# Cross-attention and FFN on one core: the first step rearranged, and the FFN groups issued one unit ahead

### Which function is being tuned?

```python
x = x + xattn(layernorm(x), ctx, Wq, bq, Wk, bk, Wv, bv, Wo, bo)
x = x + ffn(layernorm(x), W1, b1, W2, b2)

# xattn: x (4, 1024, 256), ctx (4, 77, 256); 16 query heads of 16, one key head and one value head
q = (xn @ Wq + bq).reshape(B, S, 16, 16).transpose(0, 2, 1, 3)
k, v = ctx @ Wk + bk, ctx @ Wv + bv
p = softmax(einsum('bhqd,bkd->bhqk', q, k) / sqrt(16))
o = einsum('bhqk,bkd->bhqd', p, v) ...  @ Wo + bo
# ffn
h = relu(x2n @ W1 + b1)           # 256 -> 1024
y = h @ W2 + b2                   # 1024 -> 256
```

### What was edited?

In step 0 the product of the first value bank is issued within units 5 and 6 into spare PSUM, two of the units' transposes get a PSUM buffer of their own, Wo is issued ahead of the next queries, the statistics of the next block stand behind the units, and the first scores of step 1 move into step 1. In all other steps the FFN groups 0 and 1 stand ahead of unit 0, and group k+2 behind unit k. ScalarE takes the hidden group ahead of the exponential. An FFN group or the first queries may start on the high part of the rows before the low part is made. The rows of a block are laid out with four neighbours to a partition, the context is loaded from ScalarE's queue, and the first scores stand ahead of the value projection's second part.

```diff
-    x_blk = x.rearrange("b (c t p) d -> (b c) p t d", t=NT, p=P)
+    x_blk = x.rearrange("b (c p t) d -> (b c) p t d", t=NT, p=P)
...
# TensorE
             def ffn_in(i, k, ffn_before=True):
-                if k == 1 and ffn_before:
-                    eng.wait_ge(out_done, 2 * i)
+                if k < 2 and ffn_before:
+                    eng.wait_ge(out_done, 2 * i - 1 + k)
                 if k >= 2:
                     eng.wait_ge(hf_done, 8 * i + k - 1)
-                    if k == 0 and b == HI:
-                        eng.wait_ge(x2nT_lo, 2 * i + c + 1)
+                for b in (HI, LO):
+                    for c in range(KC):
+                        if k == 0:
+                            eng.wait_ge((x2nT_hi, x2nT_lo)[b], 2 * i + c + 1)
+                        for a in ((HI, LO) if b == HI else (HI,)):
+                            last = nc.tensor.matmul(g_ps[:, k % 2, :], w1[:, a, c, k * P:(k + 1) * P], x2nT[:, b, c, :],
+                                                    start=(a == b == c == 0), stop=(b == LO and c == KC - 1))
...
+            def first_step():
+                for k in range(UNITS):
+                    eng.wait_ge(sub_done, k + 1)
+                    if k == 1:
+                        eng.wait_ge(v_made, 2)
+                    if k >= 2:
+                        eng.wait_ge(e_done, k if k > 4 else k - 1)
+                    transpose_unit(k, True)
+                    if k in FIRST_VALUES:
+                        eng.wait_ge(v_ready, 1)
+                        eng.wait_ge(e_done, NT)
+                        last = values_product(0, FIRST_VALUES.index(k), True)
+                last.then_inc(pv_ps, 1)
+                for g in range(1, VB):
+                    if g == 2:
+                        eng.wait_ge(e_done, UNITS)
+                    values_product(g, 0, True)
+                    values_product(g, 1, True).then_inc(pv_ps, 1)
+                transpose_rows(xn, xn_done, xnT_ps, 1)
+                keep_warm_weights()
+                eng.wait_ge(w_lo_pool, 1)
+                output_half(0, 0, True)
+                output_half(0, 1, True)
+                eng.wait_ge(xnT_lo, 4)
+                queries()
+                keep_warm(WARM_ROWS, t_ps[:, 1, :])
+                transpose_rows(xn2, xn2_done, x2nT_ps, 0)
...
-            def step(i, ffn, more, ffn_before=True):
-                if ffn and not ffn_before:
+            def step(i, more, second=False):
+                if second:
                     eng.wait_ge(w_lo_pool, 1 + len(pieces))
+                ffn_in(i - 1, 0, not second)
+                ffn_in(i - 1, 1, not second)
+                if second:
+                    scores_0(i)
+                    scores_1(i)
                 for k in range(UNITS):
-                    if ffn:
-                        ffn_in(i - 1, k, ffn_before)
-                    transpose_unit(i, k, ffn)
+                    eng.wait_ge(sub_done, 8 * i + k + 1)
+                    if k >= 1:
+                        eng.wait_ge(e_done, 8 * i + k)
+                    transpose_unit(k)
+                    if k + 2 < UNITS:
+                        ffn_in(i - 1, k + 2)
...
# ScalarE
+            def step(i, more):
+                for k in range(UNITS):
+                    hidden(i - 1, k)
+                    exponential(i, k)
...
# VectorE
+            def first_step():
+                for k in range(UNITS):
+                    if k > 0:
+                        maximum(0, k)
+                    if k >= 2:
+                        eng.wait_ge(subT_ps, k - 1)
+                    if k > 0:
+                        minus_maximum(0, k)
+                eng.wait_ge(x_loaded, 32)
+                stats(0, x_sb, 1, range(NT))
+                eng.wait_ge(stats_done[0], 8)
+                moments(0, 1)
+                normed(0, xn, x_sb, xn_done, 1)
+                for g in range(VB):
+                    attention(0, g, True)
+                att_low(0, 0)
+                att_low(0, 1)
+                rows_low(xnT, xnT_hi, xnT_lo, 1)
+                for tp in range(2):
+                    residual(0, tp, block_out(tp, True))
+                residual_moments(0)
+                query_low(1, (0,))
+                normed(1, xn2, x2, xn2_done, 0)
+                rows_low(x2nT, x2nT_hi, x2nT_lo, 0)
+                query_low(1, (1, 2, 3))
+                maximum(1, 0)
+                minus_maximum(1, 0)
...
# setup, TensorE: queries(True) waits for the high rows first
+            eng.wait_ge(w_hi, 1)
+            queries(True)
```

More of the change, by code:

```diff
@@ L56 @@
 POOL_HIDDEN = (2, 5)
-STAT_UNITS_0, STAT_UNITS = (2, 2, 3, 3), (1, 1, 2, 2)
+STAT_UNITS = (1, 1, 2, 2)
 X2B_UNITS = (0, 1, 2, 3)
-WARM_CTX, WARM_NORM, WARM_SCORES, WARM_ROWS, WARM_ROWS2 = 9, 6, 5, 2, 16
+WARM_CTX, WARM_ATT, WARM_ROWS = 9, 6, 5
+FIRST_VALUES = (5, 6)
+FIRST_SPARE = (1, 3)
 PASSES = ((HI, HI), (LO, HI), (HI, LO))
 def xattn_ffn(nc, x, ctx, Wq, bq, Wk, bk, Wv, bv, Wo, bo, W1, b1, W2, b2, out):
-    x_blk = x.rearrange("b (c t p) d -> (b c) p t d", t=NT, p=P)
-    out_blk = out.rearrange("b (c t p) d -> (b c) p t d", t=NT, p=P)
+    x_blk = x.rearrange("b (c p t) d -> (b c) p t d", t=NT, p=P)
+    out_blk = out.rearrange("b (c p t) d -> (b c) p t d", t=NT, p=P)
     stack = ExitStack()
@@ L152, in xattn_ffn, with subT @@
         g_ps = stack.enter_context(nc.psum_tensor("g_ps", [P, 2, 512], F32))
-        def subT(ffn, k):
-            ps = t_ps if ffn or k % 2 == 0 else g_ps
+        def subT(first, k):
+            ps = g_ps if first and k in FIRST_SPARE else t_ps
             return ps[:, :, :].rearrange("p a b -> p (a b)")[:, 0:PW]
@@ L212, in pair_rows, with block_out, values_out @@
             return slice(row, row + 2 * DH), slice(den, den + 2 * DH)
-        def block_out(ffn, more, tp):
-            if ffn and more:
+        def block_out(tp, first=False, more=True):
+            if first:
+                return (g_ps, s_ps[:, 0:2, :])[tp][:, :, 0:D]
+            if more:
                 return t_ps[:, tp, :].rearrange("p (t d) -> p t d", d=D)
-            return (t_ps, s_ps[:, 2:4, :] if ffn else g_ps)[tp][:, :, 0:D]
-        def values_bank(g):
-            return 3 - g
+            return (t_ps, s_ps[:, 2:4, :])[tp][:, :, 0:D]
+        def values_out(g, first=False):
+            return g_ps[:, g, :] if first and g < 2 else s_ps[:, 3 - g, :]
         def query_bank(m):
@@ L290, in transpose_rows, with queries @@
                             tr.then_inc(done, 1)
-            def queries():
+            def queries(first=False):
                 for m in range(KC):
-                    mm3(s_ps[:, query_bank(m), :], lambda a, c: wq[:, a, c, m * P:(m + 1) * P],
-                        lambda b, c: xnT[:, b, c, :], range(KC)).then_inc(q_ps, 1)
+                    for b in (HI, LO):
+                        for c in range(KC):
+                            if first and m == 0:
+                                eng.wait_ge((xnT_hi, xnT_lo)[b], c + 1)
+                            for a in ((HI, LO) if b == HI else (HI,)):
+                                if first and m == 0 and a == LO and c == 0:
+                                    eng.wait_ge(w_lo, 1)
+                                last = nc.tensor.matmul(s_ps[:, query_bank(m), :], wq[:, a, c, m * P:(m + 1) * P],
+                                                        xnT[:, b, c, :], start=(a == b == c == 0),
+                                                        stop=(b == LO and c == KC - 1))
+                    last.then_inc(q_ps, 1)
             def scores(u):
@@ L307, in ffn_in @@
             def ffn_in(i, k, ffn_before=True):
-                if k == 1 and ffn_before:
-                    eng.wait_ge(out_done, 2 * i)
+                if k < 2 and ffn_before:
+                    eng.wait_ge(out_done, 2 * i - 1 + k)
                 if k >= 2:
                     eng.wait_ge(hf_done, 8 * i + k - 1)
-                def rows(b, c):
-                    if k == 0 and b == HI:
-                        eng.wait_ge(x2nT_lo, 2 * i + c + 1)
-                    return x2nT[:, b, c, :]
-                mm3(g_ps[:, k % 2, :], lambda a, c: w1[:, a, c, k * P:(k + 1) * P],
-                    rows, range(KC)).then_inc(h_ps, 1)
+                for b in (HI, LO):
+                    for c in range(KC):
+                        if k == 0:
+                            eng.wait_ge((x2nT_hi, x2nT_lo)[b], 2 * i + c + 1)
+                        for a in ((HI, LO) if b == HI else (HI,)):
+                            last = nc.tensor.matmul(g_ps[:, k % 2, :], w1[:, a, c, k * P:(k + 1) * P], x2nT[:, b, c, :],
+                                                    start=(a == b == c == 0), stop=(b == LO and c == KC - 1))
+                last.then_inc(h_ps, 1)
             def ffn_out(t, out=None, waits=None):
@@ L341, in ffn_out_part, with output_half @@
                 return last
-            def output_half(i, c, ffn):
+            def output_half(i, c, first):
```

(178 more changed lines are left out.)

30 lines of the change are left out of this document (3 added, 27 removed).

### What does the profiler show before the change?

One profiled execution on the slowest core, in us unless ns is written; L12 is line 12 of the kernel. 1 busy time (PEld: TensorE's weight loads), 2 busy tenths in 40 slices (PEclk: granted clock), 3 DMA queues, 4 the chain that ended last, 5 costly groups with the idle time before them and its releaser, 6 DMA issues.

```text
span 400.9 us, 7045 instructions
## 1 busy us (share of the span) xinstructions
PE 387.5 (97%) x2514; PEld 314.6 (78%) x2514; DVE 290.8 (73%) x567; ACT 233.8 (58%) x400; POOL 160.7 (40%) x170
## 2 busy tenths in 40 slices
PE   7878889999999999999999999999999999999997
PEld 7754678679984998769985898859985799849787
DVE  4797988498965897498965898578974987636541
ACT  3658726774469346783368545793367744692460
POOL 3753028621384026720386024830286213830210
PEclk9999999999999999999999999999999999999999
DMA  4900010000200010000200002000200000000101
GB/s 123 300 6 2 2 52 2 1 2 28 79 0 2 28 53 26 0 0 26 78 0 0 26 4 74 0 0 26 78 0 0 0 26 26 2 0 2 52 2 52
DMA packets 13303, 11.85 MB, mean 30 GB/s; under 512 B 2739, under 2 KB 13031, under 8 KB 13287
## 3 DMA queue, kind: packets, MB, share of 16 engines
q1 hardware_dynamic: 12743, 11.60, 9.1%
q10 hardware_dynamic: 544, 0.03, 0.1%
HBM read 7.44 MB, written 4.19 MB: 29 GB/s over the span
## 4 chain that ended last, share of the span: by engine, by line
PE 84%; DVE 7%; ACT 5%; SPq 2%; DMA 1%; issue 1%; DVEq 0%
PE g_ps L279 40%; PE s_ps L386 11%; PE t_ps L364 8%; PE s_ps L301 8%; PE s_ps L279 7%; PE t_ps L279 5%; PE t_ps L287 3%; ACT rden L558 2%; DVE s_sub L684 2%; DVE qT L657 1%; DMA wo_raw<-in_L_xattn_Wo_dram 1%; ACT rden L563 1%; DVE smax L680 1%; SPq L236 1%; DVE st L624 1%
## 5 line engine op out<-in xcount | busy, mean ns | idle before, releaser
L279 PE MATMUL g_ps<-x2nT,w 128*128 128x512 f32 x384 | 98.8, 394 | 0.8 <-DVE x2nT L650 0.8
L826 POOL TENSOR_TENSOR hT<-h_f,hT 128x512 fp32r<-128x512 f32 x56 | 72.1, 1287 | 56.1 <-ACT h_f L535 55.0
L544 ACT ACTIVATE pT<-t_ps 128x640 f32<-128x640 f32 x60 | 42.4, 706 | 69.3 <-PE t_ps L364 68.8
L279 PEld LDWEIGHTS g_ps<-w,hT 128*128 128x128 f32 x648 | 76.0, 188 | 6.2 <-issue 5.7
L279 PEld LDWEIGHTS g_ps<-x2nT,w 128*128 128x128 f32 x384 | 68.6, 188 | 13.6 <-ACT h_f L535 1.4
L279 PE MATMUL g_ps<-w,hT 128*128 128x256 f32 x648 | 78.2, 278 | 0.0
L680 DVE TENSOR_REDUCE smax<-s_ps 128x8 f32<-128x616 f32 x64 | 50.9, 795 | 22.3 <-PE s_ps L301 21.5
L386 PE MATMUL s_ps<-pT,v_cur 128*64 128x512 f32 x256 | 58.2, 598 | 0.0
L798 POOL TENSOR_TENSOR xb<-x_sb,bo_bc 128x1024 f32<-128x1024 f32 x8 | 19.1, 2388 | 95.2 <-DVE xn L644 95.2
L684 DVE TENSOR_TENSOR s_sub<-s_ps,smax 128x616 f32<-128x616 f32 x64 | 51.2, 800 | 5.6
L301 PE MATMUL s_ps<-k_cur,qT 128*128 128x308 f32 x256 | 51.2, 321 | 1.3 <-DVE qT L657 1.3
(11 more groups left out here) (90 smaller groups left out, 445.2 us busy)
## 6 DMA issues: line engine op xcount, KB each, us to landing
x_sb<-in_x_dram SPq DMA_DIRECT2D x7, 512.0 KB, 3.5
out_dram<-x2b SPq DMA_DIRECT2D x14, 256.0 KB, 2.1
w_raw<-in_L_ffn_W_dram SPq DMA_DIRECT2D x2, 1024.0 KB, 8.4
x_sb<-in_x_dram SPq DMA_DIRECT2D x2, 256.0 KB, 3.4
out_dram<-x2b SPq DMA_DIRECT2D x4, 128.0 KB, 1.7
ctx_sb<-in_ctx_dram SPq DMA_DIRECT2D x1, 308.0 KB
wq_raw<-in_L_xattn_Wq_dram SPq DMA_DIRECT2D x1, 256.0 KB, 4.8
wo_raw<-in_L_xattn_Wo_dram SPq DMA_DIRECT2D x1, 256.0 KB, 5.0
```

The lines of the kernel that those rows point to most:

```text
L279: last = nc.tensor.matmul(o, lhs(a, s), rhs(b, s), start=(j == 0), stop=(j == n - 1))
L544: nc.scalar.activation(pT[:, hf, :, t * P:(t + 1) * P], src, ACT.Exp, scale=SCALE).then_inc(e_done, 1)
L826: nc.gpsimd.tensor_tensor(hT[:, LO, k, :], h_f[:, k % 2, :], f(hT[:, HI, k, :]), ALU.subtract).then_inc(h_lo, 1)
```

### What were the times without the change?

| what | us |
|---|---|
| time, median of 3 | 402.32 |
| the profiled execution: its own time | 402.62 |
| its span in the trace | 400.9 |
| TensorE matmuls busy (share of the span) | 387.5 (97%) |
| TensorE weight loads busy | 314.6 (78%) |
| VectorE busy | 290.8 (73%) |
| ScalarE busy | 233.8 (58%) |
| GpSimd busy | 160.7 (40%) |
| chain that ended last: TensorE, VectorE, ScalarE | 84%, 7%, 5% |

### What happened to the run time?

The edit cost 1.8% of the run time.

The changed kernel took 411.1 us (median of 4, 409.86 to 411.85) against 403.28 us for the kernel before (4 runs). The ratio is 1.0178, with a 95% interval of 1.0146 to 1.0209: slower. The profiled execution took 410.86 us, its span is 409.1 us.

What follows compares the result with a forecast made beforehand. The prediction took TensorE to bound the loop from the second step on, and VectorE's chain the first step. 402.3 + 7.3 (new wait) - 4.7 (setup and first step) = 404.9 us, range 399.5 to 408.5.

Steps and rivals of the forecast that it cites:

- TensorE bounds the loop, so a new wait there is paid in full: Loop from the second step on: TensorE busy 44.99 of 45.00 us, so savings on other engines count nothing.
- A wait of 1.05 us in each of seven steps, +7.3 us: End of later steps' units: eighth unit's transposes wait for the seventh's exponential, about 1.75 us between starts, transposes filling 0.70.
- The setup and the first step give 4.7 us back: Before step 1: earlier setup, units ending 1.5 us sooner, and an extra FFN group done, worth 1.22 us; together -4.7 us.
- 2 us from the setup: Setup: first queries no longer wait for the rows' low half (1.29 us for two), other parts overlap more; estimated 2 us.
- 1.5 from the statistics moved out of the units: First step, VectorE's chain: statistics of 0.74 us leave each of two units, so the units end 1.5 us sooner.
- The distance from the last unit to the second step's first transposes stays about the same: End of first step: moved statistics still precede the attention products on VectorE, so distance unchanged, with Wo early or late.
- The sum: Whole kernel: 402.3 + 7.3 - 4.7 = 404.9 us, range 399.5 to 408.5.
- Slower: Whole kernel: the case of a time slower by over 1%, given chance 0.32.
- the likeliest case: Whole kernel: a time within 1% of the kernel before, given chance 0.53.

### Why was the prediction wrong?

The main cause of the slower kernel is the wait that the shift of the FFN groups opened at the end of the units. With the groups one unit ahead, nothing stands between the transposes of the last two units, which share one buffer, and TensorE idles until the exponential has emptied it: 0.88 us, once in each of seven steps, 6.2 us in the list of waits. With a buffer of its own for the last unit, and nothing else changed, the kernel took 405.62 us in place of 411.10; with the clock held up by dummy matmuls, the same edit was worth 6.0 us (408.59 to 402.63). The fall of the clock cost some 2.5 us more, and the gain of about 1.0 us that was left could not pay for either.

- **TensorE bounds the loop, so a new wait there is paid in full:** right. It was busy for 44.99 of 45.00 us before, and nearly the whole wait of 6.2 us appeared in the time (5.5 to 6.0 us).
- **A wait of 1.05 us in each of seven steps, +7.3 us:** right in place and cause, sized a little high. The transposes do follow 1.79 us after those ahead of them, close to the 1.75 forecast. But TensorE's idle time is only 0.88 us of it, since its matmuls run on for some 0.2 us behind their weight loads.
- **The setup and the first step give 4.7 us back:** this is the step that failed. TensorE came to the first transposes of the second step 3.6 us later (61.54 against 57.95), with one FFN group of 1.2 us more done: a loss of about 2.4 us by the trace. VectorE's last subtraction of the first step's units was to come 3.5 us sooner (2 us from the setup, 1.5 from the statistics moved out of the units); it came 0.96 us later, and with the clock held up 0.74 us sooner (30.43 against 31.17). There were two reasons.
- **First, the clock.** The forecast has no term for TensorE's granted clock, which every slice before the change showed as full. The change removed dummy matmuls and left TensorE waiting in short stretches around the first scores and for 2.8 us ahead of Wo; the granted clock fell to 0.50, the 1.2 GHz level, from about 18 to 24 us and again from about 45 to 48. Ten small products took 2.23 us in place of 1.22. The Trainium skill (TensorE: Matmul & The Clock Gate, Part 1: The HAM clock gate) has these two levels, with the lower one for an idle array; the trace agrees on the levels, by its granted clocks of 0.50 and 1.00. Dummy matmuls in those stretches, which hold the second scores up by some 0.4 us, brought the clock back and the time from 411.10 to 408.59 us: 2.5 us.
- **Second, sizes.** The setup was to give 2 us. The first scores came only 0.54 us sooner (15.67 against 16.21). In front of them ScalarE copies Wo, still waiting 0.99 us for its load, before it copies the queries (13.30 against 13.85), however early TensorE has those: in the kernel with the buffer and the dummies, TensorE began them 1.4 us sooner than before (10.10 against 11.51), and ScalarE 0.2 us sooner (13.66). And the value products, moved behind the first scores, hold up the first exponential on ScalarE (22.52 with the clock held up, against 20.30 before). With the products put between the scores, on top of the buffer and the dummies, the kernel took 401.66 us and not 402.63. With the clock held up and the wait gone, what the forecast put at 4.7 us was worth about 1.0 us (402.63 against 403.66).
- **The distance from the last unit to the second step's first transposes stays about the same:** near. With the clock at 1.00 it was 26.5 us (32.06 to 58.57, by the transposes), against 25.9 before (32.02 to 57.95), with one FFN group more in it. But this hides a gain and a loss. Up to the low part of the normed rows that kernel was 2.6 us ahead (53.06 against 55.65); behind it VectorE then makes three of the four parts of the next block's queries (2.31 us, from 54.38), where it made three of them at 46.19 before, and TensorE waits 0.98 us for the first subtraction.
- **The sum:** 404.9 us was forecast and 411.1 measured, outside the range of 399.5 to 408.5. Slower was the right side; 1.8% was not the likeliest case, because in place of the gain set against the wait there was a loss.

That Wo's load and the order on ScalarE bound the setup, and that the order on VectorE costs the lead at the end of the first step, is read from the timelines. Which of the removed or lengthened idle stretches alone makes the clock fall was not tried.

### What carries over to other kernels?

When a group of work is moved ahead in a software pipeline, look at the last iterations, where the filler runs out: a single buffer that was hidden behind it costs a full round trip there (here 0.88 us a step, on an engine with no slack). A buffer that other work has just freed can remove it without another change of order. And when a stage is rearranged around an engine whose clock follows its load, check the granted clock in its new idle stretches: dummies that fill them can keep the real work at full speed, here worth 2.5 us.

### What was not expected of the hardware?

Idle stretches of 0.66 and 0.98 us around the first scores were enough, as this kernel stood there, for the clock to be at 0.50 some microseconds later; 5 and 7 dummies of 128 columns in them kept it at 1.00. In the kernel before, TensorE waited 0.58 and 0.73 us at the same place, and the clock stayed at 1.00 in its profiled execution. The fall is not the same in every execution: with a buffer of its own for the last unit and nothing else changed, the profiled execution had a fall around the first units and none ahead of Wo, though TensorE waited 2.9 us there, and took 402.89 us, where the median of ten was 405.62. Nor is the kernel before free of it: of 19 executions 12 had a mean granted clock of 1.00 and took 402.9 us, and 6 had 0.996 and took 404.5 (medians).
